# Seven dense tiles per turn in place of five, and the row indices fetched by the sync engine, in a graph layer kernel

## Chip, cores and metric

One core of a Trainium2 chip. The metric is the device time of the kernel in microseconds (us), the median of several executions; a smaller time is better.

## What is computed

12500 nodes with 64 features, 400000 edges sorted by their destination, 16 features per edge. In float32:

```python
h   = maximum(layernorm(x), 0)
msg = gelu(concat(h[src], edge_attr) @ W1 + b1) @ W2 + b2     # one row per edge
agg = segment_sum(msg, dst, 12500)
u   = concat(h, agg) @ W3 + b3
out = x + gelu(layernorm(u) * ln_scale + ln_bias) + h
```

`src` is random, so that each edge needs a row of a table of 12500 rows by 64 numbers (the table holds `h @ W1[:64]`).

## The kernel before

**Chunks and tiles.** 128 edges are a tile, T = 5 tiles a chunk; there are 625 chunks. For each chunk the 640 table rows are fetched into `rows[:, k, :]`, the edge part (`edge` times `w_edge`, on TensorE, in PSUM) is added to them (`argument`, VectorE), gelu is taken (`message`, ScalarE, into `msg`), and TensorE adds the messages up by destination with a one-hot matrix (`one_hot` on VectorE, `windows` on TensorE, `add_window` on VectorE into `sums`).

**Stages.** A start (layernorm, the table written to memory, 50 gathers for the raw chunks), ten mixed rounds of 6 chunks, 14 chunks called PRE, and then 50 turns of SUPER = 11 chunks (`super_round`), a last chunk and the update of the nodes. In a turn the place p = 0..10 names the chunk; ten are main chunks d = 0..9 and place TURN = 2 is the dense chunk.

**How rows come.** There are two ways.
- Main chunks: GpSimd issues one indirect DMA per tile (L653, `gather`), 128 rows each, into a ring of SLOTS = 5 buffers. Its indices lie in `idx[:, k, :]`. ScalarE copies them there from `src_all`, which holds all indices on the chip (L781, in `message`), after it has read the ring buffer (it waits on its own `msg_ready` first); GpSimd waits for `idx_ready` of that copy, and thereby for the message five chunks before.
- Dense tiles: the table lies in the chip too, as high and low part, in `lanes` (128 partitions of A1 = 14 lanes of G = 7 nodes). For a dense tile VectorE makes one-hot matrices of the lane of each edge, in two halves of 7 lanes (`lane_one_hot`, L1305, from `key`), into two buffers `lane_hot[half]`; TensorE multiplies them with the lanes (`burst`, L1018, 14 matmuls of 448 columns in each half), and VectorE picks one node of seven (`pick`, L1323 and L1328, with `mask`). Per turn there are T = 5 dense tiles, that is ten bursts, one in each place but TURN. Three of the tiles are for the dense chunk of the next turn, and two take the place of the fifth tile of main chunks d = 1 (SPARE) and d = 9 (SPARE2), whose `gather` fetches four tiles only (`part_landed`, `part2_landed`).
- The dense chunk's fourth tile is made by ScalarE: nine batches of some 14 one-column copies per turn (L742, in `fetch_rows`, into `cols`), which TensorE folds into the edge part of the dense chunk in place 1 (L956). Its fifth comes row by row: 112 DMAs of the sync engine (L505) and 16 of ScalarE (L738) per turn.

**What sets the order.** Each engine has a written program; the order within a place matters here.
- TensorE in place p: edge part of place p+1, a burst, then `windows` of place p, which wait for the message, the one-hot matrix and the add before.
- VectorE in place p: `one_hot`, the next `lane_one_hot`, every other place a `pick`, then `argument` of place p+1 (waits for its rows), `move`, `add_window` (waits for `windows`).
- ScalarE in place p: `message`, the copy of indices, one batch of `fetch_rows` in places 3 to 10 and 0.
- The sync engine issues per turn two loads of edge features (L458), the two parts of `key` (L474, `next_key`), `parity`, the list of rows, and the 112 row DMAs in places 3 to 9.

Of the kernel before, what the change touches and what calls it, by code (L numbers as in the profile page):

```python
# [51 lines left out]
SPARE, SPARE2 = 1, 9  # L52
# [24 lines left out]
def gnn_layer(nc, x, src_t, side_t, side_row, far_list, far_cols, dst_t, edge_t, side_edge_t, w1, b1, w2_t, b2, w3, b3, ln_scale, ln_bias, out):  # L77
# [38 lines left out]
    key_dram = nc.dram_tensor("key_dram", (DENSE, T * P), I32, kind="Internal").ap()  # L116
# [11 lines left out]
    with ExitStack() as ctx:  # L128
# [19 lines left out]
        HOT = A1 // 2 * P  # L148
        lane_hot = [sb(f"lane_hot{s}", [P, HOT // P, P], F32R) for s in range(2)]
        key = sb("key", [P, T * P], I32)  # L150
        picked = sb("picked", [P, G * H])
        EARLY = 2 * BJ * H + 2 * PAIRS * NP + (T + 1) // 2 * P
        assert all(hi - lo == HOT // P for lo, hi in HALVES) and 2 * HOT + T * P + G * H <= EARLY
        sb("spare_early", [P, EARLY - 2 * HOT - T * P - G * H])
# [25 lines left out]
        src_all = sb("src_all", [P, (MAINS + SLOTS) * T], I32)  # L180
        side_all = sb("side_all", [P, SIDES * T], I32)
# [10 lines left out]
        key_in = table_T[0:DENSE, lists_at:lists_at + T * P].bitcast(I32)  # L192
        lists_at += T * P
# [26 lines left out]
        digits = side_all[:, RAW * T:SIDES * T].bitcast(F32)  # L220
        mask = sb("mask", [P, T, G])
# [34 lines left out]
        ps_dense = [bank(5), bank(6), bank(5), bank(6), bank(7)]  # L256
# [5 lines left out]
        first_src_landed, raw_landed = sem("first_src_landed"), sem("raw_landed")  # L262
        table_stored, r_stored, q_stored = sem("table_stored"), sem("r_stored"), sem("q_stored")
# [14 lines left out]
        part_landed, part2_landed, parity_landed = sem("part_landed"), sem("part2_landed"), sem("parity_landed")  # L278
# [86 lines left out]

        def super_place(p):
            return 2 if p == SUPER - 1 else p % 2
# [25 lines left out]
        KEY_PARTS = [(0, (T - 1) * P), ((T - 1) * P, T * P)]  # L393
# [4 lines left out]
        BUILDS = A1 // 2 - 1  # L398
# [7 lines left out]
        def _(sp):  # L406
# [14 lines left out]
            sp.dma_start(src_all[:, 0:MAINS * T], src_t).then_inc(src_landed, 16)  # L421
            sp.dma_start(side_all[:, FIRST_SRC:SIDES * T], side_t[:, FIRST_SRC:SIDES * T]).then_inc(src_landed, 16)
# [37 lines left out]

            def refill_side(m, c):
                sp.wait_ge(u_ready, c + 1)
                load_side_edges(m + 1)
# [13 lines left out]
            def next_key(b, d):  # L477
                if d in (2 * T - 3, STEPS - 1):
                    sp.wait_ge(lane_hot_ready, b * STEPS + d + 1)
                    load_key(b + 1, d == STEPS - 1)  # L480
# [71 lines left out]
            mixed_round(BUILDS - 1, 2)  # L552
# [20 lines left out]
            for j in range(PRE):  # L573
                n = SLOTS * RAW + j
                if n + SLOTS < MAIN0:
                    refill(n, ring(n), PRE0 + j)
                if j == 1:
                    load_half(0, 0)
                if j >= PRE - STEPS:
                    next_key(0, j - (PRE - STEPS))  # L580
# [27 lines left out]
            sp.wait_ge(burst_done, STEPS * DENSE)  # L608
# [4 lines left out]
        def _(pool):  # L613
# [6 lines left out]
            nc.gpsimd.memset(src_all[:, MAINS * T:(MAINS + SLOTS) * T], 0).then_inc(filled, 1)  # L620
# [28 lines left out]
            def gather(n, k, tiles, landed):  # L649
                pool.wait_ge(idx_ready, n + 1)  # L650
                pool.nop(nofuse=True)
                for t in range(tiles):
                    nc.gpsimd.indirect_dma_start(  # L653
                        out=rows[:, k, t * H:(t + 1) * H], out_offset=None, in_=table[0:N, :],
                        in_offset=bass.IndirectOffsetOnAxis(ap=idx[:, k, t:t + 1], axis=0),
                    ).then_inc(landed, 16)

# [3 lines left out]
            for n in range(RAW * SLOTS, MAIN0 - 1):  # L661
                gather(n, ring(n), T, rows_landed[ring(n)])
            gather(MAIN0 - 1, ring(MAIN0 - 1), T - 1, part2_landed)

            def super_round(s, last=False):
                for d in range(STEPS):
                    k = ring(MAIN0 + d)
                    if d == SPARE:
                        gather(super_main(s, d), k, T - 1, part_landed)
                    elif d == SPARE2 and not last:  # L670
                        gather(super_main(s, d), k, T - 1, part2_landed)
                    else:
                        gather(super_main(s, d), k, T, rows_landed[k])
# [13 lines left out]
        def _(act):  # L687
# [61 lines left out]
            act.wait_ge(filled, 6)  # L749
            for k in range(SLOTS):  # L750
                nc.scalar.copy(idx[:, k, :], src_all[:, k * T:(k + 1) * T]).then_inc(idx_ready, 1)
# [24 lines left out]
            def message(n, k, c, at):  # L776
# [3 lines left out]
                act.wait_ge(msg_ready, c + 1)  # L780
                nc.scalar.copy(idx[:, k, :], src_all[:, bass.ds((n + SLOTS) * T, T)]).then_inc(idx_ready, 1)  # L781
# [49 lines left out]
            mixed_round(BUILDS, 2, slabs=(0,))  # L831
# [7 lines left out]
            for j in range(PRE):  # L839
                n = SLOTS * RAW + j  # L840
                message(n, ring(n), PRE0 + j, j % 2)
# [3 lines left out]
            def super_round(s, last=False):  # L845
                for p in range(SUPER):
# [3 lines left out]
                    else:  # L850
                        message(super_main(s, d), ring(MAIN0 + d), super_chunk(s, p), super_place(p))
# [29 lines left out]
        def _(pe):  # L881
# [128 lines left out]
            def burst(b, d):  # L1010
                t, half = d // 2, d % 2
# [568 lines left out]
```

## Time and profile before

| | before |
|---|---|
| median of 3 runs (lowest, highest) | 3563.18 us (3562.52, 3563.67) |
| the profiled execution | 3564.47 us |
| its span, first to last instruction | 3562.7 us |
| granted TensorE clock over the span | 0.882 |
| instructions | 88095 |

A row that names a line (L653) is about the instructions of that line of the program; "idle before" is how long the engine stood still before them and, behind the arrow, what released it. "issue" is time in which it waited for nothing that the profile shows. PE is TensorE's matmul, PEld its weight load, DVE VectorE, ACT ScalarE, POOL GpSimd, SPq the issue of a DMA by the sync engine. A PEclk of 1.00 is 2.4 GHz, 0.50 is 1.2 GHz.

### The profile page before, as it was taken

The numbers are of one execution on the slowest core, as the hardware profiler recorded it, in microseconds if no ns is written. First come the engines' busy times: TensorE is split into PE (matmuls) and PEld (weight loads), VectorE is DVE, ScalarE is ACT, GpSimd is POOL, SyncE is SP. The second block draws the span as 40 slices with busy tenths as digits, with TensorE's granted clock in tenths as the row PEclk, the third lists the DMA queues.
The fourth block names the chain that finished last, engine by engine and source line by source line (L and its number), as shares of the span: only waits on it lengthen the run. The fifth ranks groups of instructions, "written<-read, shape, count | busy, mean of one in ns | idle before, by whom it ended". The sixth has DMA issues, their size and how long they took to land.

```text
span 3562.7 us, 88095 instructions
## 1 busy us (share of the span) xinstructions
PE 2741.0 (77%) x15345; PEld 2214.0 (62%) x15346; DVE 1744.8 (49%) x3766; ACT 1708.7 (48%) x7694; POOL 2640.2 (74%) x2795
## 2 busy tenths in 40 slices
PE   2556677878887878787888887878887887888786
PEld 2344466666666666666666666666666666666666
DVE  5532344545455445454545454455454545455455
ACT  3221245555555455555554545455545554545532
POOL 7777777777777777777777777777777777777771
PEclk8655699999899999999999999899999999989895
DMA  7233312121212121112121212112221122221113
GB/s 211 64 71 85 67 39 44 39 44 39 42 40 42 40 43 40 42 39 43 38 41 40 42 41 42 40 42 40 41 41 42 40 42 40 42 41 41 41 36 75
DMA packets 207472, 174.70 MB, mean 49 GB/s; under 512 B 79527, under 2 KB 149161, under 8 KB 207046
## 3 DMA queue, kind: packets, MB, share of 16 engines
q0 software_dynamic: 89360, 94.15, 14.7%
q1 hardware_dynamic: 116365, 79.82, 8.3%
q10 hardware_dynamic: 1702, 0.24, 0.0%
q8 instruction: 16, 0.26, 0.0%
q14 instruction: 29, 0.24, 0.0%
HBM read 157.71 MB, written 16.25 MB: 49 GB/s over the span
## 4 chain that ended last, share of the span: by engine, by line
POOL 54%; issue 22%; PE 6%; ACT 6%; ACTq 4%; DMA 3%; DVE 2%; DVEq 2%; POOLq 1%; SPq 0%
POOL rows L653 53%; ACT cols L742 4%; PE psum L1018 3%; DMA rows<-table,idx 3%; ACTq L377 2%; POOL table_T L642 2%; ACTq L738 1%; PE psum L1093 1%; ACT msg L778 1%; PE psum L988 1%; DVEq L1265 1%; ACTq L742 1%; ACT idx L781 1%; DVE rows L1223 0%; DVEq L1262 0%
## 5 line engine op out<-in xcount | busy, mean ns | idle before, releaser
L653 POOL DMA_INDIRECT rows<-table,idx x2720 | 2577.0, 947 | 829.4 <-issue 811.4
L1018 PE MATMUL psum<-lanes,lane_hot 128*128 128x448 f32 x7140 | 1764.9, 402 | 23.4 <-issue 23.1
L742 ACT ACTIVATE cols<-table_T,parity 128x1 f32 x6400 | 1235.9, 280 | 879.2 <-issue 879.2
L1018 PEld LDWEIGHTS psum<-lanes,lane_hot 128*128 128x128 f32 x7140 | 1445.2, 207 | 292.2 <-issue 110.6
L988 PE MATMUL psum<-hot,msg 128*65 128x64 f32 x6250 | 534.3, 237 | 595.0 <-DVE hot L1245 567.8
L988 PEld LDWEIGHTS psum<-hot,msg 128*65 128x65 f32 x6250 | 470.4, 149 | 803.8 <-DVE hot L1245 769.5
L1223 DVE TENSOR_TENSOR rows<-rows,psum 128x320 f32<-128x320 f32 x464 | 223.4, 481 | 798.3 <-DMA rows<-table,idx 789.0
L1245 DVE TENSOR_TENSOR hot<-dst_all,psum 128x320 f32<-128x320 f32 x625 | 304.8, 488 | 588.6 <-issue 588.5
L1305 DVE TENSOR_TENSOR lane_hot<-key,psum 128x896 fp32r<-128x896 int32 x510 | 550.8, 1080 | 0.0
L778 ACT ACTIVATE msg<-rows 128x320 f32<-128x320 f32 x564 | 262.4, 465 | 601.1 <-DVE rows L1223 558.0
L944 PE MATMUL psum<-w_edge,edge 81*128 81x320 f32 x1000 | 398.5, 481 | 31.2 <-issue 30.7
L1259 DVE TENSOR_TENSOR sums_all<-sums_all,psum 65x64 f32 x625 | 135.8, 217 | 174.4 <-PE psum L988 162.2
L944 PEld LDWEIGHTS psum<-w_edge,edge 81*128 81x128 f32 x1000 | 156.5, 197 | 37.7 <-issue 37.4
L1251 DVE TENSOR_TENSOR dst_all<-dst_all,psum 128x5 f32 (+1 forms) x625 | 99.2, 159 | 142.0 <-issue 138.4
L1328 DVE TENSOR_REDUCE rows<-picked 128x64 f32<-128x448 f32 x255 | 158.1, 620 | 8.7
L1323 DVE TENSOR_TENSOR picked<-psum,mask 128x448 f32<-128x448 f32 x255 | 157.4, 617 | 0.0
L781 ACT COPY idx<-src_all 128x5 int32 (+1 forms) x564 | 110.5, 196 | 69.5
L939 PE MATMUL psum<-w_edge,edge 81*128 81x320 f32 x128 | 77.5, 704 | 15.1 <-issue 15.1
L785 ACT ACTIVATE msg<-rows 128x320 f32<-128x320 f32 x51 | 24.0, 471 | 131.7 <-DVE rows L1339 131.7
L642 POOL DMA_INDIRECT table_T<-in_x,side_all x50 | 55.2, 1104 | 15.1 <-issue 15.1
L1241 DVE TENSOR_TENSOR rows<-rows,psum 128x320 f32<-128x320 f32 x100 | 48.8, 488 | 28.8 <-DMA rows<-table,idx 17.3
L956 PEld LDWEIGHTS psum<-fold,cols 128*128 128x128 f32 x100 | 20.2, 252 | 61.5 <-ACT cols L742 61.5
(140 smaller groups left out, 674.4 us busy)
## 6 DMA issues: line engine op xcount, KB each, us to landing
rows<-table SPq DMA_DIRECT2D x5600, 0.2 KB
rows<-table,idx POOLq DMA_INDIRECT x2720, 2.5
edge<-in_edge_t SPq DMA_DIRECT2D x100, 200.0 KB
key<-key_dram SPq DMA_DIRECT2D x51, 256.0 KB
rows<-table ACTq DMA_DIRECT2D x800, 0.2 KB
key<-key_dram SPq DMA_DIRECT2D x51, 64.0 KB, 3.3
parity<-parity_dram SPq DMA_DIRECT2D x100, 32.0 KB
table_T<-table SPq DMA_DIRECT2D x7, 448.0 KB, 4.4
```

The source lines that it names most:

```text
L653: nc.gpsimd.indirect_dma_start(out=rows[:, k, t * H:(t + 1) * H], out_offset=None, in_=table[0:N, :], in_offset=bass.IndirectOffsetOnAxis( ...
L742: one = nc.scalar.activation(cols[:, e:e + 1], table_T[:, bass.ds(node, 1)], ACT.Copy, scale=parity[:, e:e + 1])
L778: nc.scalar.activation(msg[:, at, :, 0:H], rows[:, k, :].rearrange("p (t h) -> p t h", h=H), ACT.Gelu_apprx_tanh).then_inc(msg_ready, 1)
L781: nc.scalar.copy(idx[:, k, :], src_all[:, bass.ds((n + SLOTS) * T, T)]).then_inc(idx_ready, 1)
L944: nc.tensor.matmul(ps_edge[at][:, 0:T * H], edge[:, (d + SLOTS) % STEPS, :], w_edge[:], start=True, stop=True).then_inc(u_ready, 1)
L988: last = nc.tensor.matmul(ps_seg[0:H + 1, 0:W], msg[:, at, t, :], hot[:, t, :], start=(t == 0), stop=(t == T - 1))
L1018: last = nc.tensor.matmul(ps_dense[t][:, 0:G * H], lane_hot[half][:, a - lo, :], lanes[:, a, piece, :], start=(a == 0 and piece == 0), sto ...
L1223: nc.vector.tensor_tensor(rows[:, k, :], rows[:, k, :], ps_edge[at][:, 0:T * H], ALU.add).then_inc(z_ready, 1)
L1245: nc.vector.tensor_tensor(hot[:], rel_c.rearrange("p (t a) -> p t a", a=1).broadcast_to([P, T, W]), iota_t, ALU.is_equal).then_inc(hot_rea ...
L1305: nc.vector.tensor_tensor(lane_hot[half][:], key[:, t * P:(t + 1) * P].rearrange("p (a e) -> p a e", a=1).broadcast_to([P, hi - lo, P]), p ...
L1323: nc.vector.tensor_tensor(picked_v, ps_dense[t][:, 0:G * H].rearrange("p (h a) -> p h a", a=G), mask[:, t, :].rearrange("p (h a) -> p h a" ...
L1328: nc.vector.tensor_reduce(rows[:, k, to * H:(to + 1) * H], picked_v, AX.X, ALU.add).then_inc(dense_ready, 1)
```

## The change

Seven dense tiles per turn in place of five, so fourteen bursts. BURSTS says which half-tiles are multiplied in which place: places 3, 6 and 9 have two. The tiles 1 to 3 are for the dense chunk; the tiles 0, 4, 5 and 6 are the fifth tiles of the main chunks d = 2, 8, 0 and 1 (FAR_TARGETS), so that four chunks of a turn are gathered with four tiles, and d = 9 with five again. A `lane_one_hot` whose buffer is still read by a burst of its own place is made late, after `move`; others are made early, after `one_hot`. `pick` follows in the place after the tile's second burst.

The indices of the turns are no longer kept on the chip as a whole. `turn_idx` has room for the ten main chunks of one turn in two halves of five; the sync engine loads a half for the next turn once the rows of the half's last chunk have landed (`rows_come`, in places 5 and 10), and GpSimd waits for `idx_landed` at d = 0 and 5 and for `msg_ready` of the chunk five before. ScalarE's `message` in the turns has neither the copy nor the wait for its own message. `key` is loaded in parts of 4 and 3 tiles, in places 6 and 10. In the last turn there are ten bursts for five tiles.

```diff
-SPARE, SPARE2 = 1, 9
+TD = 7
+BURSTS = [[0], [1], [2], [3, 4], [5], [6], [7, 8], [9], [10], [11, 12], [13]]
+LAST_BURSTS = [[0], [1], [2], [3], [4], [5], [6], [7], [8], [9], []]
+LAST_PICKS = {3: 0, 4: 1, 6: 2, 8: 3, 10: 4}
+BANKS = [5, 6, 7, 5, 6, 7, 6]
+FAR_TARGETS = {0: (1, 2), 4: (1, 8), 5: (0, 0), 6: (0, 1)}
+SPARED = {d: (t, ahead) for t, (ahead, d) in FAR_TARGETS.items()}
...
-        src_all = sb("src_all", [P, (MAINS + SLOTS) * T], I32)
+        src_first = sb("src_first", [P, MAIN0 * T], I32)
+        turn_idx = sb("turn_idx", [P, STEPS, T], I32)
...
+            def load_idx(s, half):
+                n = super_main(s, half * SLOTS)
+                sp.dma_start(turn_idx[:, half * SLOTS:(half + 1) * SLOTS, :].rearrange("p d t -> p (d t)"),
+                             src_t[:, bass.ds(n * T, SLOTS * T)]).then_inc(idx_landed[half], 16)
...
+            def rows_come(s, d):
+                sp.wait_ge(rows_landed[ring(MAIN0 + d)], full_before(s, d, False) * (16 * T) + 16 * T)
...
+                    if p == SLOTS and not last:
+                        rows_come(s, SLOTS - 1)
+                        load_idx(s + 1, 0)
+                    if p == SUPER - 1 and not last:
+                        rows_come(s, STEPS - 1)
+                        load_idx(s + 1, 1)
                     if not last:
-                        next_key(s + 1, d)
+                        next_key(s + 1, p)
...
+            def turn_gather(s, d, tiles, landed):
+                if d % SLOTS == 0:
+                    pool.wait_ge(idx_landed[d // SLOTS], 16 * s + 16)
+                before = (s, place_of(d - SLOTS)) if d >= SLOTS else (s - 1, place_of(d + SLOTS))
+                pool.wait_ge(msg_ready, super_chunk(*before) + 1)
+                fetch(ring(MAIN0 + d), tiles, turn_idx[:, d, :], landed)
...
-            def message(n, k, c, at):
+            def message(n, k, c, at, refill=True):
...
-                act.wait_ge(msg_ready, c + 1)
-                nc.scalar.copy(idx[:, k, :], src_all[:, bass.ds((n + SLOTS) * T, T)]).then_inc(idx_ready, 1)
+                if refill:
+                    act.wait_ge(msg_ready, c + 1)
+                    nc.scalar.copy(idx[:, k, :], src_first[:, bass.ds((n + SLOTS) * T, T)]).then_inc(idx_ready, 1)
...
-                    if d is not None:
-                        burst(s + 1, d)
+                    for h in (LAST_BURSTS if last else BURSTS)[p]:
+                        burst(s + 1, h)
```

## Rows read from the trace of the kernel before

**Rows 1.** The page's part 1: busy time and share of the span by engine

```profile
PE 2741.0 (77%) x15345; PEld 2214.0 (62%) x15346; DVE 1744.8 (49%) x3766; ACT 1708.7 (48%) x7694; POOL 2640.2 (74%) x2795
```

**Rows 2.** The page's costliest groups: busy, mean ns of one, idle before with releaser

```profile
L653 POOL DMA_INDIRECT rows<-table,idx x2720 | 2577.0, 947 | 829.4 <-issue 811.4
L1018 PE MATMUL psum<-lanes,lane_hot 128*128 128x448 f32 x7140 | 1764.9, 402 | 23.4 <-issue 23.1
L642 POOL DMA_INDIRECT table_T<-in_x,side_all x50 | 55.2, 1104 | 15.1 <-issue 15.1
```

**Rows 3.** Instructions of the tile mask, 720 to 3420 us: once per turn, 45 of them

```profile
L1312 DVE TENSOR_TENSOR mask<-side_all,psum x45: 181/183/186, 746.2 to 3383.7; 128x35 f32<-128x35 f32 x45
```

**Rows 4.** Timeline of POOL, first and last of 57 (start, duration, instruction, idle before)

```profile
1989.52 0.94 POOL L653 DMA_INDIRECT rows<-table,idx  x1 [0.30 <-issue]
...
2059.42 0.94 POOL L653 DMA_INDIRECT rows<-table,idx  x1 [0.30 <-issue]
```

**Rows 5.** Waits, 720 to 3420 us (45 turns): total us, times, longest

```profile
POOL rows L653 <- issue: 645.3, 2116, 0.3
...
PE psum L988 <- DVE hot L1245: 416.7, 294, 3.2
```

**Rows 6.** Stretches: length, busy time of PE, PEld, DVE, ACT, POOL, PEclk, DMA share, GB/s

```profile
2048.50:2108.40 59.90, 48.25 (x274) 39.26 (x274) 30.05 (x66) 31.01 (x149) 45.27 (x49) 0.91 0.20 41
...
2056.00:2060.00 4.00, 3.84 (x12) 2.79 (x11) 2.64 (x7) 1.62 (x8) 3.08 (x4) 0.50 0.26 57
```

**Rows 7.** Timeline, TensorE's weight loads in a place without a wait

```profile
2006.53 0.30 PEld L944 LDWEIGHTS psum<-w_edge,edge 81*128 81x128 f32 x2
...
2006.91 2.91 PEld L1018 LDWEIGHTS psum<-lanes,lane_hot 128*128 128x128 f32 x14
...
2009.83 0.81 PEld L988 LDWEIGHTS psum<-hot,msg 128*65 128x65 f32 x10
...
2010.56 0.30 PEld L944 LDWEIGHTS psum<-w_edge,edge 81*128 81x128 f32 x2
```

**Rows 8.** Timeline, VectorE through one place with a pick

```profile
2027.80 0.49 DVE L1245 TENSOR_TENSOR hot<-dst_all,psum 128x320 f32<-128x320 f32 x1 [0.82 <-issue]
2028.20 1.08 DVE L1305 TENSOR_TENSOR lane_hot<-key,psum 128x896 fp32r<-128x896 int32 x1
...
2029.20 0.62 DVE L1323 TENSOR_TENSOR picked<-psum,mask 128x448 f32<-128x448 f32 x1
...
2032.06 0.49 DVE L1223 TENSOR_TENSOR rows<-rows,psum 128x320 f32<-128x320 f32 x1 [1.59 <-DMA rows<-table,idx]
...
2034.17 0.49 DVE L1245 TENSOR_TENSOR hot<-dst_all,psum 128x320 f32<-128x320 f32 x1 [0.82 <-issue]
```

**Rows 9.** Timeline, ScalarE from one message to the next with no wait between

```profile
2070.56 0.46 ACT L778 ACTIVATE msg<-rows 128x320 f32<-128x320 f32 x1
2071.14 0.20 ACT L781 COPY idx<-src_all 128x5 int32 x1
...
2073.31 2.70 ACT L742 ACTIVATE cols<-table_T,parity 128x1 f32 x14 [1.97 <-issue]
2075.92 0.46 ACT L778 ACTIVATE msg<-rows 128x320 f32<-128x320 f32 x1
```

**Rows 10.** Timeline, TensorE in place 1: the fold and the burst behind it

```profile
2057.01 0.50 PEld L956 LDWEIGHTS psum<-fold,cols 128*128 128x128 f32 x2 [0.66 <-ACT cols L742]
...
2057.85 3.89 PEld L1018 LDWEIGHTS psum<-lanes,lane_hot 128*128 128x128 f32 x14 [0.34 <-issue]
```

**Rows 11.** Timeline of the sync engine's queue, a turn: first row DMAs, list behind the last

```profile
2001.23 18.19 SPq L505 DMA_DIRECT2D rows<-table  x48
...
2046.72 0.23 SPq L487 DMA_DIRECT2D sp_list<-lists_dram  x1
```

**Rows 12.** Timeline of the start: a VectorE instruction and a gather beside it

```profile
91.29 3.49 DVE L1187 TENSOR_TENSOR table_T<-table_T,raw_mean 128x3200 f32<-128x3200 f32 x1
91.36 4.24 POOL L653 DMA_INDIRECT rows<-table,idx  x1 [0.30 <-issue]
```

More of the change, by code:

```diff
@@ L262, in gnn_layer @@
         first_src_landed, raw_landed = sem("first_src_landed"), sem("raw_landed")
+        idx_landed = [sem(f"idx_landed{s}") for s in range(2)]
         table_stored, r_stored, q_stored = sem("table_stored"), sem("r_stored"), sem("q_stored")
@@ L648, in _, with fetch @@
             pool.wait_ge(table_stored, 16 * 2 * NB)
-            def gather(n, k, tiles, landed):
-                pool.wait_ge(idx_ready, n + 1)
+            def fetch(k, tiles, found, landed):
                 pool.nop(nofuse=True)
@@ L1061, in _ @@
                 first, end = end, load_end(PRE0 + j)
-                if j >= PRE - STEPS:
-                    burst(0, j - (PRE - STEPS))
+                if turn_of(j) >= 0:
+                    for h in BURSTS[turn_of(j)]:
+                        burst(0, h)
                 windows(j % 2, PRE0 + j, first, end)
@@ L1433, in _ @@
                 one_hot(rel_c)
[L1434 to L1443 removed]
+                p = turn_of(j)
+                if p >= -1:
+                    turn_hots(-1, p, late=False)
+                if p > 0:
+                    turn_picks(-1, p)
+                if j + 1 == PRE:
+                    super_argument(0, 0, c + 1, (j + 1) % 2)
+                elif n + 1 in PRE_SPARED:
+                    part_argument(-1, PRE_SPARED[n + 1], ring(n + 1), c + 1, (j + 1) % 2)
+                else:
+                    before = len([m for m in range(n + 1) if ring(m) == ring(n + 1) and m not in PRE_SPARED])
+                    argument(before, ring(n + 1), c + 1, (j + 1) % 2)
                 next_base = load_base(c + 1)
                 move(rel_c, first)
+                if p >= -1:
+                    turn_hots(-1, p, late=True)
                 add_window(base, 0, first)
@@ L1545, with tile_of @@
     src_c = src.reshape(chunks, T * P)
-    side_c, own = src_c[side].copy(), src_c[side[RAW:]]
-    for tile, first, count in ((T - 1, RAW * (SLOTS + 1) + pre + SPARE, dense - 1),
-                               (T - 2, RAW * (SLOTS + 1) + pre - 1, dense - 1)):
-        spare = [first + b * (2 * SLOTS + 1) for b in range(count)]
-        side_c[RAW:-1, tile * P:(tile + 1) * P] = src_c[spare][:, (T - 1) * P:T * P]
+    raw_c, own = src_c[side[:RAW]], src_c[side[RAW:]]
+    turn0 = RAW * (SLOTS + 1) + pre
+    turn = 2 * SLOTS + 1
+    last_of = src_c[:, (T - 1) * P:T * P]
+    def tile_of(b, t):
+        if t not in FAR_TARGETS:
+            return own[b, (t - 1) * P:t * P]
+        ahead, d = FAR_TARGETS[t]
+        return last_of[turn0 + (b - ahead) * turn + d + (d >= TURN)]
+    lists = [np.concatenate([tile_of(b, t) for t in range(TD)]) for b in range(dense - 1)]
+    lists.append(np.concatenate([own[dense - 1], own[dense - 1, 0:(TD - T) * P]]))
+    lists = np.stack(lists)
     rows_of, cols_of = own[:, (T - 1) * P:T * P], own[:, (T - 2) * P:(T - 1) * P]
```

210 lines of the change are left out of this document (117 added, 93 removed).

## The prediction, made before the changed kernel had run

> **What bounds the kernel now.** I read the page's engine shares first. TensorE is busiest with 77%, GpSimd (POOL) has 74% [rows 1]. Busy share doesn't decide. POOL's costliest group is one line, the gathers L653: 2720 of them, 2577.0 us busy and 829.4 us idle, of which 811.4 us are "issue", no wait at all [rows 2]. Then the timeline of POOL: 57 gathers start between 1989.52 and 2059.42 us, 56 steps in 69.90 us, one every 1.248 us, 0.94 us of work and 0.30 us of gap [rows 4]. A turn has 10 × 5 − 2 = 48 gathers, so 48 × 1.248 = 59.9 us. The mask, made once per turn, comes 45 times from 746.2 to 3383.7 us: 2637.5 / 44 = 59.94 us [rows 3]. So a turn lasts as long as its gathers, and in the waits of 45 turns POOL waits 0.3 us at most, for "issue" [rows 5]. TensorE in the same turns stands for VectorE's one-hot matrix 416.7 us, 9.3 us per turn [rows 5]; that matrix is late because VectorE stood for rows in `argument`. All others follow POOL.
>
> **Gathers.** Four of ten main chunks are gathered with four tiles instead of two of ten: 46 gathers per turn, 57.4 us. Counted over the program: before 564 × 5 − 100 = 2720, after 2820 − 200 = 2620 (50 each for d = 0 and 1; for d = 2 and 8 one in PRE and 49 in turns). 100 × 1.248 = 124.8 us less on POOL. This is the gain if POOL still sets the turn; what follows asks whether it does.
>
> **POOL's own waits.** `msg_ready` replaces `idx_ready`, and `idx_landed` is added at two of ten chunks. The event is older by ScalarE's copy, 0.58 + 0.20 us after the start of the message [rows 9], and comes some four chunks before the gather. A computed wait stands between two chunks now as well, and the gap is 0.3 us there as anywhere [rows 5]; I take 0. Bounds: 0 and one more gap of 0.30 us for each of 500 chunks, 150 us (a rival below).
>
> **TensorE.** In a place without a wait, edge part to edge part is 2010.56 − 2006.53 = 4.03 us, of which the burst is 2009.83 − 2006.91 = 2.92 us, the rest 1.11 us [rows 7]. After: 14 × 2.92 + 11 × 1.11 = 40.9 + 12.2 = 53.1 us, and 0.84 us from fold to burst in place 1 [rows 10], 53.9 us. That is 3.5 us below 57.4, at full clock. Before, by the same sum, it was 42.2 us. Granted is 0.91 over a turn, 0.50 at 2056 us, the stretch behind the turn's boundary [rows 6]; the falls follow places in which TensorE stood for rows. With 3.5 us to stand in instead of some 18, I expect a clock of 0.96 or more in the turns.
> The Trainium skill ("TensorE: Matmul & The Clock Gate", Part 1) says that the throttled clock is the default state and that activity releases it; by that the added bursts raise the clock, as I take it here. Its section on the back-to-back issue gap gives N / 2.4 + 2.5 ns, 189 ns for 448 columns, 2.65 us for 14, and by that the sum would be 50.1 us; the row has 2.92 us, and I use the row.
>
> **VectorE.** One place with a one-hot, a lane one-hot and a pick takes 2034.17 − 2027.80 = 6.37 us, less 1.59 us of waiting for rows: 4.78 us [rows 8]. The lane one-hot is 1.00 us of it (2028.20 to 2029.20), the pick 1.27 (2029.20 to 2032.06 less 1.59), the rest 2.51 us. After, per turn: 11 × 2.51 + 14 × 1.00 + 7 × 1.27 = 50.5 us, and an estimated 1.8 us for mask, memset and the loop's end: 52.3 us, against 46 before. 5 us of room. The places with two bursts have the least work on VectorE and stand behind those with the most (places 2, 5, 8: two lane one-hots and a pick, 5.8 us), and the late lane one-hots have a `windows` and an edge part (1.1 us, [rows 7]) and a first burst before TensorE needs them. I cost them at nothing; the cover gone, each late one costs up to 1.0 us, six per turn, but only beyond the 3.5 us.
>
> **ScalarE.** From message to message with a batch and no wait: 2075.92 − 2070.56 = 5.36 us; from the copy on it is 4.78 us [rows 9]. The copy and its wait go, so a place takes between 4.78 and 5.36 us; I take 4.9, as the register loads behind the message no longer wait for its end. Nine batches: 44 us.
>
> **The ring that no engine's sum shows.** The nine batches run from the message of place 3 to `cols`, which the fold of place 1 awaits. From there: fold to burst 0.8, burst 2.9 [rows 10, 7], windows to add 0.9 (estimate), then VectorE's add to one-hot 1.0, one-hot 0.4, lane one-hot 1.0, pick 1.3, message 0.5 [rows 8, 9] gives 8.8 us to the message of place 3. The turn can't be shorter than 9 × 4.9 + 8.8 = 52.9 us. With the copy kept it would be 9 × 5.36 + 8.8 = 57.0.
>
> **The sync engine.** It issues row DMAs at 18.19 / 48 = 0.38 us each, 112 per turn, and is done with them 45.5 us after the dense message (2001.23 to 2046.72) [rows 11]. Two index loads add an issue each, less than 1 us. The new wait in place 5 has five batches of row DMAs behind it (80 rows); it is reached after 32 rows, some 12 us after the dense message, when the rows of d = 4 come, so I add up to 2 us. The last row then lands some 50 us after the dense message (landing 2 us, estimate), and the next dense `argument` wants it at 57: hidden by 7 us. In place 10 the rows of d = 9 are long there. POOL wants each half of the indices some 20 us after it is loaded. `key` grows from 5 to 7 tiles (448 KB), DMA is busy 0.20 [rows 6]; 0.
>
> **VectorE beside POOL.** A gather beside a VectorE instruction with both inputs on chip memory took 4.24 us [rows 12]. The lane one-hots read one input there and one in PSUM, and no gather in turns is lengthened by them (0.94 us, [rows 4]).
> The Trainium skill ("SBUF — State Buffer", "Who interferes with whom") says that the port pair shared by the two is an exclusive lock, but for VectorE instructions with two SBUF inputs or in a 2-port mode only; were the four lane one-hots and two picks of that kind, their 6.5 us per turn would be POOL's. The rows agree with its exception.
>
> **Start and end.** The big index table is loaded as 320 columns instead of 2820. The 50 gathers of the start take 55.2 + 15.1 = 70.3 us [rows 2] against 50 × 1.248 = 62.4; at most these 7.9 us can go, at least nothing. I take 1 us. The end is as before.
>
> **Sum.** The profiled execution took 3564.5 us, span 3562.7, the median is 3563.2. 3563.2 − 124.8 − 1 = **3437.4 us**.
>
> **Rivals.**
> - *The ring or a double place takes over.* If ScalarE's place stays near 5.36 us, the ring is 57.0 us, and with slow-clock bursts in it (3.89 for 2.91, [rows 10, 7]; one to two of them) 58 to 59.3 us. For it: three engines then have sums above 50 us, coupled in every place. Against: the copy goes, TensorE has room. At 58.3 us per turn: 50 × (59.9 − 58.3) = 80 us less, 3483 us.
> - *Slower: bursts stay as long as they are on average.* The mean matmul of L1018 takes 1764.9 / 7140 = 0.247 us of busy time [rows 2], 3.46 us per burst. If the clock doesn't rise, TensorE needs 14 × 3.46 + 11 × 1.11 + 0.84 = 61.5 us, 1.6 us more than a turn now: 3563 + 80 = 3643 us. It binds from 3.16 us per burst on and makes the kernel slower from 3.34 us. Against: the long bursts stand behind waits that go.
> - *POOL's gap grows*: 10 chunks × 0.30 us per turn, 60.4 us: 3563 − 125 + 150 = 3588 us. For it: two waits with computed values. Against: such a wait is there now and doesn't show.
> - *The change does nothing for POOL* because index loads come late: against it stand the 20 us above.
>
> **Chances.** Forecast 0.74, ring or double place 0.17, TensorE slower 0.04, POOL's gap 0.03, another delay 0.02. The range holds the forecast with its bounds (8 us below by the start) and about half of the first rival: 3430 to 3485 us. About 0.2% (7 us) is what a measurement of this kernel can tell from no change. Faster 0.91, same 0.02, slower 0.07.
>
> **What would show it.** Right: gathers every 1.248 us with 0.30 us of "issue" throughout, the mask every 57.4 us, 2620 gathers, PEclk 0.95 or above in turns, VectorE still waiting for rows some 5 us per turn. Ring: POOL waits for ACT's message, TensorE for `cols` for more than 1 us per turn. TensorE slower: DVE waits for `windows`, PEclk at 0.9 or less, POOL waits. Gap: L653's idle time above 0.31 us at chunk starts. Sync: a dense `argument` that waits for a DMA of L505.

## The result, and the profile after

| | before | after |
|---|---|---|
| median on one chip, 4 runs each (lowest, highest) | 3562.85 us (3562.16, 3563.67) | 3527.51 us (3525.76, 3528.89) |
| span of the profiled execution | 3562.7 us | 3526.1 us |
| granted TensorE clock over the span | 0.882 | 0.912 |

The ratio is 0.990, 95% interval 0.988 to 0.992: 35 us faster, where 126 us were forecast. The 100 gathers are gone, and each one is still 0.94 us with 0.30 us behind it. What didn't come is the turn of 57.4 us. From the page of after, the engine shares (against [rows 1]), the instruction queue, and the costliest groups (against [rows 2]); then the tile mask between 720 and 3420 us (against [rows 3]):

```profile
PE 3096.3 (88%) x18145; PEld 2719.6 (77%) x18146; DVE 2035.1 (58%) x4166; ACT 1607.2 (46%) x7189; POOL 2544.3 (72%) x2694
...
q14 instruction: 269, 2.20, 0.2%
...
L699 POOL DMA_INDIRECT rows<-table,turn_idx x2302 | 2172.3, 944 | 784.4 <-issue 649.7
L1077 PE MATMUL psum<-lanes,lane_hot 128*128 128x448 f32 x9940 | 2309.5, 387 | 8.6 <-DVE lane_hot L1363 8.0
```

```profile
L1370 DVE TENSOR_TENSOR mask<-side_all,psum x46: 198/200/202, 737.8 to 3411.2; 128x49 f32<-128x49 f32 x46
```

(3411.2 − 737.8) / 45 = 59.41 us per turn, only 0.5 less than before. GpSimd's idle time is no longer "issue" alone. The waits of after in that stretch (against [rows 5]):

```profile
POOL rows L699 <- issue: 590.2, 1910, 1.4
DVE hot L1303 <- issue: 557.1, 410, 6.2
...
PE psum L1045 <- DVE hot L1303: 159.9, 42, 4.0
...
POOL rows L699 <- ACT msg L834: 126.5, 170, 3.2
```

GpSimd now waits for messages. TensorE stands for the one-hot matrix only 42 times, about once per turn, but 3.8 us each. And VectorE, ahead of that matrix, has an idle time of up to 6.2 us in which it waits for nothing. The timeline of VectorE at the end of a turn, in after: the last addition, then the first one-hot of the next turn.

```profile
2034.72 0.21 DVE L1317 TENSOR_TENSOR sums_all<-sums_all,psum 65x64 f32 x1
2040.78 0.49 DVE L1303 TENSOR_TENSOR hot<-dst_all,psum 128x320 f32<-128x320 f32 x1 [5.85 <-issue]
```

And the same two in before:

```profile
2051.57 0.21 DVE L1259 TENSOR_TENSOR sums_all<-sums_all,psum 65x64 f32 x1
2054.21 0.49 DVE L1245 TENSOR_TENSOR hot<-dst_all,psum 128x320 f32<-128x320 f32 x1 [2.43 <-issue]
```

6.06 us against 2.64. In the trace's sequencer records the first instruction behind VectorE's backward branch begins 3.50 us after the branch (median of 49), in before 0.24 us. The page of before has this instead of 269 packets on the queue of instructions:

```profile
q14 instruction: 29, 0.24, 0.0%
```

240 packets more in 49 turns are five per turn, of 8 KB each (2.20 MB for the 269). I read this as VectorE fetching its loop anew in every turn; the experiments test it. The loop is 393 instructions long in the program, that of before 375.

### The profile page after: what moved, and what is told of

It reads as the page before. It is cut to its first block, busy times and chain, and to the rows that moved or that the text cites. A ratio compares the mean times of both kernels' runs of the same rounds, so it can differ in the third digit from the quotient of the medians.

```text
span 3526.1 us, 94037 instructions
## 1 busy us (share of the span) xinstructions
PE 3096.3 (88%) x18145; PEld 2719.6 (77%) x18146; DVE 2035.1 (58%) x4166; ACT 1607.2 (46%) x7189; POOL 2544.3 (72%) x2694
## 4 chain that ended last, share of the span: by engine, by line
PE 68%; issue 11%; POOL 10%; DVE 5%; DVEq 4%; DMA 1%; ACT 0%; POOLq 0%; ACTq 0%; SPq 0%
PE psum L1077 49%; PE psum L1045 9%; POOL rows L699 8%; PE psum L1001 7%; DVEq L1323 2%; DVE lane_hot L1363 2%; PE psum L1010 2%; POOL table_T L689 1%; PE psum L1153 1%; DVEq L1320 1%; DVE rows L1385 1%; DVE picked L1380 1%; DVE hot L1303 1%; DVEq L1326 1%; DMA table_T<-in_x,side_all 0%
## 5 line engine op out<-in xcount | busy, mean ns | idle before, releaser
L699 POOL DMA_INDIRECT rows<-table,turn_idx x2302 | 2172.3, 944 | 784.4 <-issue 649.7
L1077 PE MATMUL psum<-lanes,lane_hot 128*128 128x448 f32 x9940 | 2309.5, 387 | 8.6 <-DVE lane_hot L1363 8.0
L1077 PEld LDWEIGHTS psum<-lanes,lane_hot 128*128 128x128 f32 x9940 | 1922.5, 194 | 245.8 <-DVE lane_hot L1363 10.9
L1045 PEld LDWEIGHTS psum<-hot,msg 128*65 128x65 f32 x6250 | 496.8, 150 | 384.0 <-DVE hot L1303 322.0
L1363 DVE TENSOR_TENSOR lane_hot<-key,psum 128x896 fp32r<-128x896 int32 x710 | 769.3, 1084 | 32.5 <-PE psum L1077 32.5
L1045 PE MATMUL psum<-hot,msg 128*65 128x64 f32 x6250 | 518.9, 235 | 279.0 <-DVE hot L1303 263.6
L699 POOL DMA_INDIRECT rows<-table,idx x318 | 310.3, 976 | 100.1 <-issue 96.0
L1001 PE MATMUL psum<-w_edge,edge 81*128 81x320 f32 x1000 | 378.9, 460 | 0.0
L1385 DVE TENSOR_REDUCE rows<-picked 128x64 f32<-128x448 f32 x355 | 220.1, 620 | 12.1
L1380 DVE TENSOR_TENSOR picked<-psum,mask 128x448 f32<-128x448 f32 x355 | 219.3, 618 | 0.0
L996 PE MATMUL psum<-w_edge,edge 81*128 81x320 f32 x128 | 74.4, 678 | 15.0 <-issue 15.0
L1010 PE MATMUL psum<-w_edge,edge 81*128 81x320 f32 x100 | 64.1, 742 | 0.0
```

The lines of the kernel that those rows point to most:

```text
L699: nc.gpsimd.indirect_dma_start(out=rows[:, k, t * H:(t + 1) * H], out_offset=None, in_=table[0:N, :], in_offset=bass.IndirectOffsetOnAxis( ...
L1001: nc.tensor.matmul(ps_edge[at][:, 0:T * H], edge[:, (d + SLOTS) % STEPS, :], w_edge[:], start=True, stop=True).then_inc(u_ready, 1)
L1010: nc.tensor.matmul(ps_edge[at][:, 0:T * H], edge[:, SIDE_EDGE, :], w_edge[:], start=True, stop=False, skip_group_check=True)
L1045: last = nc.tensor.matmul(ps_seg[0:H + 1, 0:W], msg[:, at, t, :], hot[:, t, :], start=(t == 0), stop=(t == T - 1))
L1077: last = nc.tensor.matmul(ps_dense[t][:, 0:G * H], lane_hot[half][:, a - lo, :], lanes[:, a, piece, :], start=(a == 0 and piece == 0), sto ...
L1363: nc.vector.tensor_tensor(lane_hot[half][:], key[:, t * P:(t + 1) * P].rearrange("p (a e) -> p a e", a=1).broadcast_to([P, hi - lo, P]), p ...
```

## The experiments

The theory: this fetch, which stalls VectorE once per turn at a place where TensorE waits for it, is what keeps the turn at 59.4 us. The rivals: the ring with the double bursts sets the turn (the first rival of the prediction), or GpSimd is slowed by its new waits. Against the ring speaks already that TensorE waits for `cols` only once in these turns, for 0.5 us, where the prediction's sign was more than 1 us per turn. "Dead" instructions below are waits inside the branch for a chunk's second window, which is never taken on this data. All ratios are to before on the same chip, which took 3562 to 3570 us.

**Shorter, shorter and lengthened again, moved, and the same stall put into before.** a_short takes VectorE's bounds check of each base away:

```diff
-                return dve.value_load(base_tab[0:1, bass.ds(c, 1)], min_val=0, max_val=N - 1)
+                return nc.s_assert_within(dve.value_load(base_tab[0:1, bass.ds(c, 1)]), 0, N - 1,
+                                          skip_runtime_bounds_check_because="the table is made by this program")
```

> The kernel after, with the bounds checks of VectorE's loads of each chunk's base left out: its turn loop is 371 instructions instead of 393 (the loop of before has 375) and begins 79 instructions earlier in the program. Nothing that is computed or waited for changes. Theory, a stall at VectorE's loop end: in the kernel after the first instruction behind VectorE's backward branch comes 3.50 us late (0.24 in before), and about 5 packets of 8 KB per turn come on the instruction queue (none in before). Here the stall goes: add of place 10 to one-hot of place 0 back from 6.2 to about 2.7 us, no packets per turn, turn 57.4 us instead of 59.48, 3527.5 - 45 x 2.05 = 3435, within 3425 to 3450. Rival, the ring with the double bursts sets the turn: the turn stays within 59.2 to 59.6 us although the stall goes (the 3.4 us reappear as VectorE's waits for messages or for rows), 3520 to 3530. Rival, the stall isn't from the loop's size or place: it stays at 3.5 us, 3520 to 3530.

a_short_dead22, a_move64 and b_dead33 add dead instructions: in `more_windows`

```diff
                 with dve.If(end > first + 1):
+                    for _ in range(dead):
+                        dve.wait_ge(filled, 1)
```

called from each place of the turn, or once from the last chunk ahead of the loop.

> The run before (short loop) with 22 instructions put back into VectorE's turn loop, inside a branch that is never taken on this data (2 in each of the 11 places), so that nothing more is executed but the loop is 393 instructions long again; it begins where the short one does. Theory by size: a loop of 393 doesn't stay in VectorE's instruction memory wherever it lies, the stall of 3.5 us and the 5 packets per turn come back, 3520 to 3530. Theory by place: the memory holds blocks of 128 instructions (8 KB), and what counts is how many blocks the loop touches; by the positions of the 5 packets in the kernel after its loop begins some 8 instructions ahead of a block's end and closes at the end of another, while this one begins 79 earlier and ends 79 earlier: it touches one block less, no stall, time as of the short one within 5 us. Rival, executed checks rather than stall: as the short one.

> The kernel after as it is, all 393 instructions and every check, with 64 instructions that are never executed laid ahead of VectorE's turn loop (inside a branch not taken), so that the loop only lies elsewhere. Theory by place: it now begins some 56 instructions into a block of 128 and ends 65 into the fourth, one block less than before, no stall: loop end 2.7 us, no packets on the instruction queue in the turns, turn 57.4 us, 3435 within 3425 to 3450. Theory by size: stall stays, 3527 within 5. Ring rival: 3520 to 3530 with the stall gone.

> The kernel before, with 33 instructions that are never executed in VectorE's turn loop (3 in each of 11 places): 408 instead of 375. By size and by place it no longer stays: about 5 packets of 8 KB per turn, and the first instruction behind the backward branch some 3.5 us late instead of 0.24. What the time does tells how much of such a stall the turn can hide where gathers set it: between 3563 (all hidden by VectorE's waits for rows) and 3563 + 49 x 3.3 = 3725; expected near 3600, because rows waits of the later places take up part of it. If it stays at 3563 with no packets, the cause isn't the loop's size or place.

Measured: a_short 3459.04 us, 0.969 [0.967, 0.970]; a_short_dead22 3454.01 us, 0.968 [0.966, 0.970]; a_move64 3457.57 us, 0.969 [0.967, 0.970]. Nearly the time forecast for a cure (3449 to 3452 us by the ratios, for 3425 to 3450), but not the cure: each still fetched 86 packets in 1500 to 2500 us (after: 85), and the gap behind the branch was 2.8 to 2.9 us. Both theories on what makes the loop stay were wrong, size below 375 as well as "one block less". The stall had only shrunk by 0.7 us, which made the turns 57.4 to 58.0 us. b_dead33 fetched 84 packets there, stalled 3.4 us, and took no longer at all, where I had expected some 37 us more: 3569.59 us against 3569.32, ratio 1.000 [0.999, 1.001]. Its one-hot at the turn's end stood as late as in after:

```profile
2052.45 0.21 DVE L1260 TENSOR_TENSOR sums_all<-sums_all,psum 65x64 f32 x1
2058.95 0.49 DVE L1246 TENSOR_TENSOR hot<-dst_all,psum 128x320 f32<-128x320 f32 x1 [6.28 <-issue]
```

So a stall of 3.4 us is free where GpSimd's gathers set the pace and VectorE waits for rows anyway (610.6 us of it in 720 to 3420 us of before, 472.6 here), and isn't where TensorE has 3.5 us of room.

**The loop that stays.** a_again is the kernel after once more. a_short_m79 and a_short_m87 are a_short with 79 and 87 dead instructions ahead of the loop; a_nowin leaves `more_windows` out of VectorE's turns.

> The kernel after, unchanged, beside the others on one chip, so that they can be compared with it directly. Expected by every theory: 0.99 of before (0.988 to 0.992), turn 59.5 us, the stall at VectorE's backward branch 3.5 us, 5 packets of 8 KB per turn.

> The short loop (371 instructions), moved by 79 never executed instructions ahead of it, so that it begins where that of the kernel after begins, 14 instructions behind where the loop of before does. The three variants so far all still fetched 5 packets per turn and stalled 2.8 us (3.5 in the kernel after), also with 371 instructions, while before with 375 fetches none: size alone doesn't decide. Theory by place, in its new form: the memory keeps the block in which the engine is, the next and the two before, blocks of 128 instructions, so a loop holds only if it lies within three blocks (384 instructions); 371 hold only from a start within the first 13 of a block, 375 within the first 9, 393 nowhere. If the blocks lie with respect to the loop as in before, this one holds: no packets, gap behind the branch 0.24 us, turn 57.4 us, 3440 to 3450 at this chip's speed (before is 3569 here). If they don't, 2.8 to 3.5 us stall, 3457 to 3527. Rival, something else than place decides (a different instruction count by the profile's own bookkeeping): stall stays.

> As the run before, 8 instructions further on. By the same theory it holds as well if the block's edge is between 5 ahead of the loop's start of the kernel after and 8 behind it; of the two starts at least one should hold. Holding: no packets, 57.4 us per turn, 3440 to 3450. Not holding: near an edge two blocks are fetched before the first instruction runs (3.5 us, as in the kernel after), far from it one (2.8 us).

> The kernel after with VectorE's branch for a chunk's second and further windows left out of the turns (it is never taken on this data, where every chunk has one window): a loop of 261 instructions that begins where that of the kernel after does. It would hold in three blocks from any start. Theory, the stall is the whole of what the forecast missed: no packets, gap 0.24 us, loop end 2.6 us, POOL's 57 gathers back to back at 1.248 us plus 0.3 per place, turn 57.4 us, 3440 to 3450 at this chip's speed, and VectorE and TensorE wait for rows again. Ring rival: turn 58 to 59.5 us though no stall is left. If the stall stays with 261 instructions, it isn't what the memory holds, but the branch itself.

Measured: a_again 3525.67 us, 0.989 [0.988, 0.991]; a_short_m79 3447.34, 0.968 [0.966, 0.969]; a_short_m87 3449.80, 0.968 [0.967, 0.970]; a_nowin 3448.36, 0.968 [0.967, 0.970]. The last three have no packet on the instruction queue in 1500 to 2500 us and a gap of 0.24 us. 371 instructions held from two starts and not from the first.

**The same code from the same start, only longer; and an edge.**

> The short loop moved by 79 (which held: no packets in the turns, gap 0.24 us, turn 57.44 us, 3447 us), with 22 never executed instructions back in the loop, 2 in each place. It executes exactly the same instructions from the same start; only the loop is 393 long instead of 371. Theory (a loop holds only within three blocks of 128, 384 instructions): it can't hold; 5 packets per turn and the stall are back. How much: from this start 2.8 to 3.6 us behind the branch, and the time 3457 (as with 2.8 us) to 3527 (as with 3.5 us). If the lighter code (11 checks fewer per turn) is what made the time, it stays at 3447 with no stall.

> The short loop of 371, moved by 71 instead of 79. It held from two starts, 1186 and 1194 (counted in VectorE's instructions of the program); for both to lie within 384 a block has to begin between 1181 and 1186. This start is 1178, some 3 to 8 instructions ahead of the block's edge: it doesn't hold. Two packets before the first instruction and 3.5 us, as in the kernel after: about 3515 to 3530. If the size alone mattered between 371 and 393, it holds: 3447.

a_m79_dead22 took 3509.18 us, 0.983 [0.981, 0.985]: the packets (84), the gap (3.5 us) and by the ratios 55 us are back, with not one executed instruction more in the turns than in a_short_m79. Its tile mask, 58.98 us per turn:

```profile
L1374 DVE TENSOR_TENSOR mask<-side_all,psum x46: 198/199/201, 735.4 to 3389.6; 128x49 f32<-128x49 f32 x46
```

a_short_m71 was a miss of mine: it held (no packets, 0.24 us; one time, 3454.72 us beside 3570.26). By the theory that I had then (a loop stays if it lies within three blocks of 128 instructions, 384 in all), loops of 371 from 1178 and from 1194 can't both stay: from 1178 to 1565 it is 387. Put together, by the position of the loop among VectorE's instructions in the built programs:

| start to end | size | stays |
|---|---|---|
| 1172 to 1547 (before) | 375 | yes |
| 1178 to 1549, 1186 to 1557, 1194 to 1565 | 371 | yes |
| 1186 to 1447 (a_nowin) | 261 | yes |
| 1107 to 1478 (a_short) | 371 | no |
| 1107 to 1500, 1186 to 1579 (after, a_m79_dead22), 1250 to 1643 | 393 | no |
| 1172 to 1580 (b_dead33) | 408 | no |

One reading fits all rows: four blocks of 128 instructions are kept, and the next is asked for some way into each. That a block has 128 is part of the reading. It gives 393 instructions a place, 1300 to 1693, which is 128 behind 1172, and it gives one for 371 at which they don't stay, 1210 to 1581:

**The kernel after, unchanged, only moved.**

> The kernel after as it is, with all its checks and all 393 instructions in VectorE's turn loop; only 114 never executed instructions are laid ahead of the loop. So far loops held from the starts 1172 (375 instructions), 1178, 1186 and 1194 (371), and not from 1107 (371, 393), 1250 (393) and 1186 (393), 1172 (408). The edges expected for three blocks fell (a start of 1178 held). Theory in its third form: four blocks of 128 instructions are kept, and the next is asked for some way into each, so a loop holds if it begins in a block that begins at or ahead of 1172 (and behind 1122) and ends ahead of the fourth such point, which lies between 1565 and 1579, each modulo 128. By it 393 instructions hold from a start of 1172, and so from 1172 + 128 = 1300, which is this one: no packets in the turns, gap 0.24 us behind the branch, turn 57.44 us, 0.9675 of before, 3446 at a before of 3562. A theory by size (393 is too long anywhere): 5 packets per turn, 0.969 to 0.990 of before.

> The short loop of 371, moved by 103: start 1210, end 1581. The same theory: it ends behind the point between 1565 and 1579 at which a fifth block is asked for, so it doesn't hold, although 371 instructions from 1194 did: 5 packets per turn, a stall of 2.8 us, 3455 to 3470. By size alone it holds: no packets.

```diff
-                more_windows(rel_c, first, base, end)
+                more_windows(rel_c, first, base, end, 228 if j == PRE - 1 else 0)
```

(Two waits make one instruction.) a_move114 took 3448.93 us, 0.968 [0.966, 0.969]: the kernel after, every check in it, some 79 us faster for lying elsewhere. Its rows: the end of a turn; the mask, (3313.0 − 730.1) / 45 = 57.40 us; the waits from 720 to 3420 us; and the stretch 720 to 3300 us (busy time of PE, PEld, DVE, ACT, POOL, then PEclk).

```profile
2040.75 0.22 DVE L1317 TENSOR_TENSOR sums_all<-sums_all,psum 65x64 f32 x1 [0.28 <-PE psum L1045]
2043.64 0.49 DVE L1303 TENSOR_TENSOR hot<-dst_all,psum 128x320 f32<-128x320 f32 x1 [2.67 <-issue]
```

```profile
L1372 DVE TENSOR_TENSOR mask<-side_all,psum x46: 199/200/202, 730.1 to 3313.0; 128x49 f32<-128x49 f32 x46
```

```profile
POOL rows L699 <- issue: 641.0, 2102, 0.3
...
DVE rows L1283 <- DMA rows<-table,turn_idx: 396.9, 133, 9.7
DVE hot L1303 <- issue: 312.2, 288, 2.7
...
PE psum L1077 <- DVE lane_hot L1365: 110.7, 84, 2.1
...
PE psum L1045 <- DVE hot L1303: 22.6, 13, 10.8
```

```profile
720.00:3300.00 2580.00, 2451.30 (x14838) 2138.65 (x14836) 1614.81 (x3323) 1332.75 (x6240) 1949.95 (x2067) 1.00 0.22 44
```

GpSimd is back to 0.3 us of "issue" at most, VectorE waits for rows again, TensorE's 159.9 us of waiting for the matrix are 22.6 (all but 2.0 of them behind 3300 us, where the turns end), and the clock is 1.00 (0.96 in the same stretch of after). TensorE now stands for the lane one-hots instead, 2.5 us per turn, because VectorE is late from waiting for rows; GpSimd's pace covers it. a_short_m103 didn't stay, as expected (85 packets, gap 3.5 us), but took 3503.80 us (one time) where I had expected the milder stall: what decides between 2.8 and 3.5 us stays open. In the traces with 3.5 us two packets come ahead of the first instruction, in those with 2.8 us one.

**One part undone: ScalarE's copy of the indices.** The indices still come by the sync engine, but ScalarE copies them behind each message, and GpSimd waits for the copy.

```diff
+            def copy_idx(k, c, s, d):
+                if d % SLOTS == 0:
+                    act.wait_ge(idx_landed[d // SLOTS], 16 * s + 16)
+                act.wait_ge(msg_ready, c + 1)
+                nc.scalar.copy(idx[:, k, :], turn_idx[:, d, :]).then_inc(idx_ready, 1)
```

> The loop that holds (371, moved by 79), with one part of the change undone: ScalarE copies each chunk's indices again behind its own message (it waits for its message, copies, and GpSimd waits for the copy instead of for the message); the load of the indices by the sync engine stays. By the forecast's sum ScalarE's ring then needs 57.0 us per turn beside GpSimd's 57.4, with one copy and one wait more (0.46 us per place by the rows of before): the turn stays within 57.4 to 57.9 us, 3447 to 3470. Rival, the double bursts behind the ring take over (the rival of the forecast, 58.3): 3480 to 3500. That would mean that the indices by the sync engine are what lets seven tiles pay.

3468.60 us, 0.971 [0.969, 0.973] against 0.968 [0.966, 0.969] of a_short_m79. The turn is (3349.1 − 734.0) / 45 = 58.11 us, 0.7 above GpSimd's pace, and the waits show the ring:

```profile
POOL rows L699 <- issue: 593.9, 1925, 1.5
...
PE psum L1022 <- ACT cols L796: 111.5, 45, 2.7
...
POOL rows L699 <- ACT idx L841: 52.6, 125, 1.8
```

TensorE's fold waits for `cols` 2.5 us in every turn. This is the rival of the prediction, seen where the copy is kept: the ring needs 58.1 us with it, not 57.0. The copy taken away is worth about 0.35% here. That the rest is the seven tiles' isn't shown by a run of its own.

**What limits next.** Two and four gathers per turn fewer, on the loop that stays. These two kernels leave out the rows of the dropped tiles and so don't compute the layer; they only show limits. The edit for two:

```diff
+SPARED.update({3: (None, 0), 7: (None, 0)})
```

> The loop that holds, with two gathers fewer per turn: the fifth tile of the places of steps 3 and 7 isn't fetched in the turns (those rows are stale, so part of the result isn't that of the reference). Theory: GpSimd's 57 gathers at 1.248 us and 0.3 us per place set the turn of 57.44 us; without two of them it is ready after 54.9. The next limit then shows: by the forecast's sum TensorE 53.9 and VectorE 52.3 us, by the kernel after, where a stall of 3.6 us made 59.5, about 55.9. Expected 55.5 us per turn within 54.9 to 56.2, 50 x 1.9 = 95 us less: 3350, within 3320 to 3385. Rival, GpSimd doesn't set the pace but the ring does: 57.4 us and 3447 stay.

> The loop that holds (371, moved by 79) with four gathers fewer per turn (the fifth tiles of the places of steps 3, 5, 6 and 7 aren't fetched in the turns, so part of the result isn't that of the reference). With two fewer the turn was 55.04 us, still GpSimd's own pace. With four fewer GpSimd is ready after 52.45 us. What shows is the next limit: by the forecast's sums TensorE at 53.9, VectorE at 52.3 us; by the stalled variants (59.5 with 3.65 us of stall, 59.0 with 3.35) between 55.0 and 55.8, which the 55.04 of the run with two fewer caps. Expected 53.9 to 55.0 us, TensorE rarely idle, time 3330 - 0.1 to 1.1 x 50: 3275 to 3328. If it is 52.5, GpSimd still sets the pace and TensorE's sum was too high.

a_m79_less2 took 3330.26 us, 0.933 [0.931, 0.935], a_m79_less4 3307.57, 0.928 [0.926, 0.930]. The masks and, for the second, the stretch 1000 to 3000 us and two waits of 720 to 3200 us:

```profile
L1375 DVE TENSOR_TENSOR mask<-side_all,psum x45: 198/199/201, 774.0 to 3194.6; 128x49 f32<-128x49 f32 x45
```

```profile
L1375 DVE TENSOR_TENSOR mask<-side_all,psum x45: 199/200/202, 770.5 to 3187.6; 128x49 f32<-128x49 f32 x45
```

```profile
1000.00:3000.00 2000.00, 1963.76 (x12026) 1736.21 (x12026) 1287.10 (x2694) 1071.07 (x5072) 1444.04 (x1531) 1.00 0.22 44
```

```profile
PE psum L1014 <- ACT cols L800: 26.3, 45, 0.7
...
PE psum L1078 <- issue: 19.0, 45, 0.5
```

The first gives (3194.6 − 774.0) / 44 = 55.01 us, still GpSimd's pace (its longest wait is 0.3 us). Two gathers fewer again give only 54.93 us, so GpSimd no longer sets the turn. TensorE is busy 1963.76 / 2000 of 54.93 us = 53.9 us, at clock 1.00, and stands 1.0 us in every turn around the fold, 0.6 for `cols` and 0.4 for nothing shown. So the next limit lies at TensorE, and ScalarE's last batch ahead of the fold has a small part in it. The ring rival (57.4 us stay) is refuted for the kernel without the copy.

**The tail.** In a_move114 the time behind the last gather's start is 91.1 us, in before 82.4. The timeline of a_move114:

```profile
3352.46 3.70 SPq L521 DMA_DIRECT2D region<-q_dram  x10
...
3355.91 0.94 POOL L699 DMA_INDIRECT rows<-table,turn_idx  x1 [0.30 <-issue]
3364.10 0.49 DVE L1283 TENSOR_TENSOR rows<-rows,psum 128x320 f32<-128x320 f32 x1 [9.69 <-DMA rows<-table,turn_idx]
```

The last dense burst now ends ahead of the last gathers, its end starts five loads of 600 KB, and the last rows are added 8.2 us after their gather began. One wait more for the sync engine:

```diff
             sp.wait_ge(burst_done, HB * S + LAST_HB)
+            rows_come(S - 1, STEPS - 1)
```

> The kernel after with its VectorE loop moved by 114 instructions (which held: 3448.9 us at a before of 3563.8), and one wait more: the sync engine starts its five last loads of 600 KB only when the rows of the last chunk have come. In the moved kernel the last gather is issued at 3355.9 us and VectorE adds its rows only at 3364.1, 8.2 us later, while the five loads run since 3352.5 (the last dense burst, at whose end they start, now ends ahead of the last gathers); in before the last gather is issued at 3480.3, the loads start beside it, and its rows are added at 3482.6, 2.4 us later. Theory, the loads hold up the last gathers: the rows are added at about 3358.3, the tail behind the last gather is 85 us instead of 91.1, and the time 3443 (5 to 6 us less), 0.966 of before. Rival, the loads are needed early: started 6 us later they come late for VectorE's additions at 3372 and later, and the time stays at 3449 or rises. Rival, the 8.2 us are the gathers' own: no change.

3443.25 us, 0.966 [0.965, 0.967], against 0.968 [0.966, 0.969] without the wait. The two were timed on different chips and the intervals overlap, but all times of the one (3440.8 to 3444.0 us) lie below all of the other (3448.1 to 3449.3), at medians of before of 3564.2 and 3563.8. The rows are added 2.5 us after the last gather's start, and the tail is 85.5 us:

```profile
3356.69 0.94 POOL L700 DMA_INDIRECT rows<-table,turn_idx  x1 [0.30 <-issue]
```

```profile
3359.20 0.49 DVE L1284 TENSOR_TENSOR rows<-rows,psum 128x320 f32<-128x320 f32 x1 [3.67 <-DMA rows<-table,turn_idx]
```

This is the fastest version that computes the layer: the change as it was, its VectorE loop moved, and one wait. 3.1 us of the tail's growth stay open.

## Why the prediction was right in its sign and wrong in its size

- **Gathers: right.** 2620 of them, still 1.248 us apart when not waiting. The last one starts at 3355.9 us in a_move114 and at 3480.3 in before: 124.4 us, with a start of 1 to 2 us in it, for 125.8 forecast.
- **GpSimd's waits: right.** 0.30 us between chunks with the computed waits and the index waits; the bound of 150 us was far off.
- **TensorE: right in its work, 1 us short in its waits.** 53.9 us per turn were forecast, of which 0.3 us is standing ahead of the burst, and 53.9 us of work were measured (a_m79_less4); with its waits around the fold TensorE needs 54.9, so the room was nearer 2.5 us than 3.5. The clock in the turns was 0.96 with the stall and 1.00 without.
- **VectorE: the step that failed.** The sum put "an estimated 1.8 us for mask, memset and the loop's end". From the last addition to the first one-hot took 2.6 us in before (median), so that the estimate was right for that kernel, and 6.2 us in after; 3.3 us of the difference are the wait behind the branch to code that is no longer there. I had taken the loop's end from no row, and never counted how many instructions the loop has or looked at the instruction queue, whose 29 packets in before were on the page.
- **And it was put into the wrong sum.** VectorE with 3.6 us more is 55.9 us, still below 57.4; by engine sums the stall is hidden. It isn't, because it stands at one point, and TensorE waits there. Two rows of windows of after, behind the stall (PEclk is the third number from the end):

```profile
2041.00:2045.00 4.00, 3.67 (x18) 3.16 (x19) 3.26 (x7) 0.47 (x1) 2.89 (x4) 0.62 0.25 49
2045.00:2049.00 4.00, 4.00 (x26) 3.55 (x26) 2.29 (x6) 0.47 (x1) 3.08 (x4) 0.95 0.15 28
```

  TensorE stands 159.9 / 42 = 3.8 us and then runs 8 us at 0.62 and 0.95, which loses 1.5 + 0.2 us. 53.9 + 3.8 + 1.7 = 59.4 us, and the turn was 59.4. Over all turns of after:

```profile
720.00:3300.00 2580.00, 2413.01 (x14296) 2144.65 (x14295) 1553.49 (x3206) 1269.54 (x6009) 1890.09 (x2003) 0.96 0.22 44
```

  TensorE isn't busy for 167.0 of 2580 us, and 156.0 of them it waits for the one-hot matrix; another 11.0 are three waits of 3.7 us at the same instruction for nothing shown. So it has no other wait, and sets the turn. In a_short it stands 2.6 us per turn and its work takes 2460.08 / 2580 of 57.9 = 55.2 us, 1.3 more than 53.9. The room that the prediction gave TensorE was spent by one wait and the slow clock behind it. The split is worked out from rows; that the stall costs the time is shown by the runs with it taken out and put back (55 to 79 us).
- **The ring: the rival's time without its cause.** 59.4 us per turn lay just beyond the 58 to 59.3 of the first rival (the forecast's range took it at 58.3). Of its two signs GpSimd's wait for ScalarE's message was there, and went with the stall; TensorE's wait for `cols` wasn't. The ring's sum with the copy kept, 57.0 us, was 1.1 us too low.
- **"The end is as before": wrong by 4 to 9 us**: 86.7 us behind the last gather in after, 91.1 in a_move114. A burst that ends earlier starts loads earlier, into the last gathers.
- **The range** (3430 to 3485) left out a cost that no sum had a line for.

So of the 90 us missed, 84 are the fetch (last gather at 3439.5 us in after, 3355.9 in a_move114) and some 4 the tail.

The Trainium skill ("Runtime: NRT & Kernel Launch", "Instruction fetch mechanics") says that most engines (TensorE has more) keep 512 instructions, refilled in blocks of 16 KiB, which are 256 instructions, and that a taken branch whose target isn't in the current two-page window waits for a fetch. The trace agrees that such a branch stalls (2.8 to 3.5 us here), and by the reading above the kept stretch is about that long. It doesn't agree in the unit: packets are of 8 KB, and loops held from 1172 to 1547, from 1194 to 1565 and from 1300 to 1693, and no placing of two blocks of 256 takes in all three.

## What to carry to other kernels

Count the instructions of an engine's loop body when a change adds to it, and look for packets on the instruction queue inside the loop: there should be none, and here a few instructions, or where the loop begins, decided it. Ask of a stall not whether the engine's sum has room but who waits at that point, and what clock TensorE has behind it. And when a stage ends earlier, look at what its end starts, and what that runs into.

## What the runs showed of the hardware

- VectorE kept a loop of 393 instructions from one start and refetched it from three others; a loop of 371 stayed from 1178 to 1194 and not from 1107 or 1210. Five packets of 8 KB per turn come where it doesn't stay. A rule for other loops than these isn't shown.
- From the backward branch to the next instruction it then takes 2.8 or 3.5 us instead of 0.24, and no busy share shows it; dead code inside a branch not taken counts for the length and the place of a loop as executed code does (a_m79_dead22, a_move114).
- TensorE's clock fell behind a wait of some 4 us (0.62 over the next 4 us, 0.95 over the four behind), and was 1.00 over 2580 us where its waits were short and work filled 95% of the time.
- Five loads of 600 KB, at 181 to 263 GB/s, went with rows of a gather that were added 8.2 us after its start; with the loads behind them it was 2.5 us.
